# A bound of all attention scores, and a branch to code that subtracts each query's maximum

### What does this kernel compute?

```python
xn = _layernorm(x)
# attention, 32 heads, 4 latent values per key
C_q, C_kv = xn @ Wq_d + bq_d, xn @ Wkv_d + bkv_d
q = (C_q @ W_qk + b_qk).reshape(b, s, 32, 4)
scores = einsum('bqhd,bkd->bhqk', q, C_kv) / sqrt(4)
attn = softmax(scores, axis=-1)
V = (C_kv @ Wv_u + bv_u).reshape(b, s, 32, 128)
s = einsum('bhqk,bkhd->bqhd', attn, V).reshape(b, s, 4096) @ Wo + bo
# feed-forward: base weights, top 2 of 28 gates, low-rank experts of rank 8
g = silu(xn @ base_W.T + lora_out)
x = x + s * g          # x is 4 x 2048 x 4096
```

### What does the change do?

VectorE takes the largest absolute value of the keys and of each query tile. Their products, summed over the latent values of a head by one small matmul (the extra "r", in step 57), bound every score. VectorE compares the largest bound with 64 and writes a flag. Ahead of step 60 TensorE, ScalarE and VectorE each load the flag into a register and branch on it. If it is set they run new code (`large_scores`) that finds each query's maximum over all keys, puts its negative into two spare rows of the query tiles, repeats the 60 steps made so far, and returns. That code lies behind the end of each engine's program, which now ends with a jump over it. The constants take one more small transfer.

```diff
+    LIM = 64.0
+    UG = 60
+    extra_at[UG - 3].append(("r", 0, 0))
+        range_at = {22: (("c", 0),), 23: (("c", 1),), 38: (("q", 4, 0),), 39: (("q", 4, 1),), 43: (("q", 5, 0),),
+                    44: (("q", 5, 1),), 49: (("q", 6, 0),), 50: (("q", 6, 1),), 54: (("q", 7, 0),), 55: (("q", 7, 1),)}
+        for n, u in enumerate((27, 28, 33, 34)):
+            range_at[u] = (("q", n, 0), ("q", n, 1))
@@ TensorE, an extra
+            elif kind == "r":
+                t.wait_ge(v_rs, 5)
+                pair_free(t, e)
+                t.matmul(pair_bank(e, 0)[0:1, 0:32], ones1[:, :], gsum[:, :], start=True, stop=True,
+                         skip_group_check=True).then_inc(p_rng, 1)
@@ TensorE
             for u in range(STEPS):
+                if u == UG:
+                    t.wait_ge(v_flag, 1)
+                    t.br_ne(t.value_load(flag[0:1, 0:1]), 0, on_true="pe_large", on_false="pe_on")
+                    nc.switch_bb("pe_on")
...
+            t.br("pe_end")
+            nc.switch_bb("pe_large")
+            large_scores(t)
+            t.br("pe_on")
+            nc.switch_bb("pe_end")
@@ ScalarE and VectorE: the same branch ahead of step UG, the same jump at the end
@@ VectorE, the extra
+            elif kind == "r":
+                v.wait_ge(p_rng, 1)
+                v.tensor_reduce(gtop[:, :], src[0:1, 0:32], op=ALU.max, axis=AX.X).then_inc(v_top1, 1)
+                v.wait_ge(v_top1, 1)
+                v.tensor_scalar(flag[:, :], gtop[:, :], LIM, None, ALU.is_gt).then_inc(v_flag, 1)
@@ VectorE
-            v.wait_ge(d_small, 16 * 5)
+            v.wait_ge(d_small, 16 * 6)
+            def range_of(piece):
+                if piece[0] == "c":
+                    h = piece[1]
+                    v.wait_ge(*((a_ck, 4), (v_cko, 4))[h])
+                    v.tensor_reduce(gmax[:, h:h + 1], ckv4[:, h * T:(h + 1) * T], op=ALU.max, axis=AX.X,
+                                    apply_absolute_value=True).then_inc(v_rng, 1)
+                else:
+                    _, n, c = piece
+                    v.wait_ge(*((v_q, 2 * n) if n > 0 else (a_q, 2)))
+                    v.tensor_reduce(gmax[:, 2 + 2 * n + c:3 + 2 * n + c], qslot(c, n // 4, n % 4), op=ALU.max, axis=AX.X,
+                                    apply_absolute_value=True).then_inc(v_rng, 1)
+            def ranges():
+                v.wait_ge(v_rng, 18)
+                v.tensor_reduce(gprod[:, 0:8], gmax[:, 2:18].rearrange("p (n c) -> p n c", c=2), op=ALU.max,
+                                axis=AX.X).then_inc(v_rs, 1)
+                v.tensor_reduce(gprod[:, 8:9], gmax[:, 0:2], op=ALU.max, axis=AX.X).then_inc(v_rs, 1)
+                v.wait_ge(v_rs, 3)
+                v.tensor_scalar(gprod[:, 0:8], gprod[:, 0:8], gprod[:, 8:9], None, ALU.mult).then_inc(v_rs, 1)
+                v.wait_ge(v_rs, 4)
+                v.tensor_tensor(gsum.ap().rearrange("p (n j) -> p n j", j=4), gprod[:, 0:8].unsqueeze(2).to_broadcast([128, 8, 4]),
+                                grp.ap().unsqueeze(1).to_broadcast([128, 8, 4]), ALU.mult).then_inc(v_rs, 1)
@@ VectorE, each step: after the step's feed-forward output and extras
+                for piece in range_at.get(u, ()):
+                    range_of(piece)
+                if u == max(range_at):
+                    ranges()
@@ the start
-            for src, dst in ((did, id_f), (dsel2, sel2), (dbias, biasv), (dbqk, bqk), (dbo, bo_f)):
+            for src, dst in ((did, id_f), (dsel2, sel2), (dbias, biasv), (dbqk, bqk), (dbo, bo_f), (dgrp, grp)):
```

More of the change, by code:

```diff
@@ L130, in build @@
     did = nc.dram_tensor("idm", [128, 128], F32, kind="ExternalInput")
+    dgrp = nc.dram_tensor("grp", [128, 4], F32, kind="ExternalInput")
     dwo = nc.dram_tensor("wol", [KT, 128, 16 * 256], F32, kind="ExternalInput")
@@ L160, in build @@
         boh = sbuf("boh", [128, KT], F32)
+        grp = sbuf("grp_f", [128, 4], F32)
+        ones1 = sbuf("ones1", [128, 1], F32)
+        gmax = sbuf("gmax", [128, 18], F32)
+        gprod = sbuf("gprod", [128, 10], F32)
+        gsum = sbuf("gsum", [128, 32], F32)
+        gtop = sbuf("gtop", [1, 1], F32)
+        flag = sbuf("flag", [1, 1], mybir.dt.int32)
         fa = sbuf("fa", [128, 4 * 2 * CH], F16)
@@ L236, in build @@
         v_mo, v_cko = sem("v_mo"), sem("v_cko")
+        v_rng, v_rs, v_top1, v_flag, p_rng = sem("v_rng"), sem("v_rs"), sem("v_top1"), sem("v_flag"), sem("p_rng")
+        g_here, g_sc, g_max, g_neg, g_q, g_exp, g_z = (sem("g_here"), sem("g_sc"), sem("g_max"), sem("g_neg"), sem("g_q"),
+                                                       sem("g_exp"), sem("g_z"))
         small_at = [[] for _ in range(KT)]
@@ L403, in pair_free @@
                 t.wait_ge(v_ka, 2)
+            elif kind == "r":
+                t.wait_ge(v_top1, 1)
             elif kind == "m":
@@ L464, in extra_mms, with large_scores @@
                 mm.then_inc(p_f, 1)
+        def large_scores(t):
+            t.wait_ge(a_exp, 2 * UG)
+            t.wait_ge(g_here, 1)
+            for ti in range(16):
+                q = qslot(ti // 8, (ti // 4) % 2, ti % 4)
+                for j in range(4):
+                    rows = slice(32 * j, 32 * j + 6)
+                    for qb in range(4):
+                        n = ti * 16 + j * 4 + qb
+                        if n > 0:
+                            t.wait_ge(g_max, n)
+                        for k in range(4):
+                            mm = t.matmul(bank(k), q[rows, qb * 128:(qb + 1) * 128], ckv4[rows, k * CH:(k + 1) * CH],
+                                          start=True, stop=True, skip_group_check=True)
+                        mm.then_inc(g_sc, 1)
+                t.wait_ge(g_neg, 2 * ti + 2)
+                for qb in range(4):
+                    mm = t.matmul(bank(4)[:, qb * 128:(qb + 1) * 128], abuf[:, qb * 128:(qb + 1) * 128], id_b[:, :],
+                                  start=True, stop=True, skip_group_check=True)
+                mm.then_inc(g_z, 1)
+                t.wait_ge(g_q, ti + 1)
+            for u in range(UG):
+                c, hf, i2, kt = step(u)
+                if u > 0:
+                    t.wait_ge(g_exp, 2 * u)
+                if 0 < u <= UG - 2:
+                    av_mms(t, u - 1)
+                for j in range(4):
+                    mm = t.matmul(bank(j), ckv4[32 * j:32 * j + 6, kt * 128:(kt + 1) * 128],
+                                  qslot(c, hf, i2)[32 * j:32 * j + 6, :], start=True, stop=True, skip_group_check=True)
+                mm.then_inc(g_sc, 1)
+            t.wait_ge(g_exp, 2 * UG)
         def scores(t, u):
@@ L482, in scores, with av_mms @@
                     mm.then_inc(p_sc, 1)
+        def av_mms(t, u):
+            c, hf, i2, kt = step(u)
+            for j in range(4):
+                mm = t.matmul(bank(6)[32 * j:32 * j + 32, :], kaug[:, kt * 56 + 24 - 8 * i2:kt * 56 + 56 - 8 * i2],
+                              pslot(u, j // 2)[:, (j % 2) * CH:(j % 2 + 1) * CH],
+                              start=(u % 64 == 0), stop=(u % 64 == 63), skip_group_check=True)
+            return mm
         def av(t, u):
-            c, hf, i2, kt = step(u)
-            first, last = u % 64 == 0, u % 64 == 63
             if u == 0:
@@ L491, in av @@
                 t.wait_ge(v_ka, 2)
-            if first and u > 0:
+            if u % 64 == 0 and u > 0:
                 t.wait_ge(v_nd, u // 64)
             t.wait_ge(a_exp, 2 * u + 2)
[L495 to L499, removed]
+            av_mms(t, u).then_inc(p_av, 1)
         def stat_mms(t, x, sq, kt):
@@ L764, in prog_scalar @@
             for u in range(STEPS):
+                if u == UG:
+                    s.wait_ge(v_flag, 1)
+                    s.br_ne(s.value_load(flag[0:1, 0:1]), 0, on_true="act_large", on_false="act_on")
+                    nc.switch_bb("act_on")
                 if u == B_STEP[1] + 2:
@@ L789, in prog_scalar @@
                         tanh(e)
+            s.br("act_end")
+            nc.switch_bb("act_large")
+            for u in range(UG):
+                s.wait_ge(g_sc, 256 + u + 1)
+                for half in range(2):
+                    s.activation(pslot(u, half), bank(2 * half, 2), AF.Exp).then_inc(g_exp, 1)
+            s.br("act_on")
+            nc.switch_bb("act_end")
         def centre(v, c, kt):
@@ L882, in prog_vector @@
             v.memset(ones8[:, :], 1.0).then_inc(v_one, 1)
+            v.memset(ones1[:, :], 1.0).then_inc(v_rs, 1)
             v.memset(latw[:, :], 0.0).then_inc(v_latw, 1)
@@ new lines, in large_scores @@
+            def large_scores():
+                v.memset(abuf[:, 0:CH], 0.0).then_inc(g_here, 1)
+                z = abuf[:, 0:CH].rearrange("p (t j r) -> p t j r", t=4, j=4)
+                for ti in range(16):
+                    for n in range(16 * ti, 16 * ti + 16):
+                        v.wait_ge(g_sc, n + 1)
+                        v.tensor_reduce(tbuf[:, n:n + 1], bank(0, 4), op=ALU.max, axis=AX.X).then_inc(g_max, 1)
```

(21 more changed lines are left out.)

### What did one profiled run look like?

The page is one execution under the profiler, slowest core; times in us unless marked ns, Lnnn a source line. Parts: engine busy times, 40 slices in busy tenths (PEclk is TensorE's granted clock), DMA queues, the critical chain, the costliest instruction groups (busy, mean ns, idle before and its releaser), DMA issues.

```text
span 851.8 us, 15556 instructions; the slowest of 8 cores (843.4 to 851.8 us)
## 1 busy us (share of the span) xinstructions
PE 792.5 (93%) x5584; PEld 294.9 (35%) x5584; DVE 260.1 (31%) x362; ACT 606.1 (71%) x628; POOL 81.4 (10%) x157
## 2 busy tenths in 40 slices
PE   1988999999999999999999999999999999999894
PEld 0333443333333333333333333333333333334342
DVE  1000359943311112111001323231422222236687
ACT  2444366478888897888988778888878888892231
POOL 4236113000000000000000000000000000000000
PEclk9999999999999999999999999999999999999998
DMA  8999999880787777677888868995432354537898
GB/s 122 160 165 163 163 164 162 149 139 15 139 152 131 125 132 130 125 138 135 150 151 158 154 138 156 179 187 141 127 78 40 77 139 92 114 78 191 222 317 289
DMA packets 40041, 123.26 MB, mean 145 GB/s; under 512 B 4096, under 2 KB 5504, under 8 KB 32288
## 3 DMA queue, kind: packets, MB, share of 16 engines
q0 software_dynamic: 21840, 88.55, 62.3%
q1 hardware_dynamic: 18128, 33.71, 12.2%
HBM read 194.01 MB, written 16.78 MB: 247 GB/s over the span
## 4 chain that ended last, share of the span: by engine, by line
PE 74%; DMA 12%; issue 5%; ACT 4%; DVE 4%; POOL 0%; DVEq 0%; ACTq 0%; SPq 0%; POOLq 0%
PE arena L369 48%; PE arena L479 9%; PE arena L496 8%; DMA xb<-xT_own 5%; ACT pbuf L784 4%; DMA xr<-xT_own 4%; DMA bw<-bwl 3%; PE arena L461 2%; PE arena L444 2%; DVE xb L796 1%; PE arena L506 1%; PE arena L514 1%; DMA outT<-xr 1%; DVE tbuf L870 1%; DVE xr L878 1%
## 5 line engine op out<-in xcount | busy, mean ns | idle before, releaser
L784 ACT ACTIVATE pbuf<-arena 128x1024 bf16<-128x1024 f32 x512 | 490.7, 1024 | 97.0 <-PE arena L479 92.2
L369 PE MATMUL arena<-xb,bwr 128*128 128x512 bf16 x1920 | 473.9, 382 | 10.3 <-DVE fb L801 8.0
L369 PEld LDWEIGHTS arena<-xb,bwr 128*128 128x128 bf16 x1920 | 168.7, 98 | 261.8 <-issue 98.0
L801 DVE TENSOR_TENSOR fb<-arena,rstd 128x512 f16<-128x512 f32 x50 | 34.5, 691 | 273.8 <-PE arena L369 273.8
L479 PE MATMUL arena<-q,ckv 6*128 6x512 bf16 x1024 | 110.3, 384 | 4.4 <-ACT pbuf L784 4.0
L496 PE MATMUL arena<-pbuf,kaug 128*32 128x512 bf16 x1024 | 78.8, 384 | 0.0
L479 PEld LDWEIGHTS arena<-q,ckv 6*128 6x128 bf16 x1024 | 29.8, 91 | 118.6 <-issue 117.0
L699 ACT ACTIVATE xsq<-xb 128x1024 bf16<-128x1024 bf16 x32 | 33.7, 1056 | 41.1 <-DMA xb<-xT_own 38.5
L304 POOL DMA_DIRECT2D bwr<-bwl x28 | 14.8, 530 | 427.6 <-PE arena L369 416.9
L870 DVE SCALAR_TENSOR_TENSOR tbuf<-arena,boh,tbuf 128x512 f32<-128x512 f32 x64 | 45.0, 744 | 18.0 <-PE arena L461 18.0
L727 ACT ACTIVATE xsq<-xst 128x1024 bf16<-128x1024 bf16 x32 | 32.6, 1051 | 20.8 <-PE arena L507 11.5
(11 more groups left out here) (139 smaller groups left out, 426.6 us busy)
## 6 DMA issues: line engine op xcount, KB each, us to landing
wor<-wol POOLq DMA_DIRECT2D x32, 1024.0 KB, 14.1
bwr<-bwl POOLq DMA_DIRECT2D x28, 1088.0 KB, 10.8
xr<-xT_own SPq DMA_DIRECT2D x32, 512.0 KB, 7.7
outT<-xr SPq DMA_DIRECT2D x32, 512.0 KB, 6.5
xb<-xT_own POOLq DMA_DIRECT2D x32, 256.0 KB, 18.0
xst<-xT_oth POOLq DMA_DIRECT2D x32, 256.0 KB, 22.6
xst<-la POOLq DMA_DIRECT2D x4, 504.0 KB, 19.9
bwr<-bwl POOLq DMA_DIRECT2D x6, 256.0 KB, 22.9
```

What stands on the lines that cost most here:

```text
L369: return t.matmul(bank(k), w, x, start=(ki == 0), stop=(ki == NKI - 1), skip_group_check=True)
L784: s.activation(pslot(u, half), bank(p, 2), AF.Exp).then_inc(a_exp, 1)
L801: v.tensor_tensor(fslot(mo, c), bank(k), rstd[:, tok(c)], ALU.mult).then_inc(v_f, 1)
```

### How fast was the old version?

| | before |
|---|---|
| time, median of 3 runs (lowest to highest) | 855.39 us (853.29 to 855.93) |
| the profiled execution's own time, and its span | 853.32 us, 851.8 us |
| TensorE (PE) busy | 792.5 us, 93% |
| ScalarE (ACT) busy | 606.1 us, 71% |
| exponentials, L784, 128x1024 | 512, mean 1024 ns |
| VectorE (DVE) busy | 260.1 us, 31% |
| chain that ended last | PE 74%, DMA 12%, issue 5%, ACT 4%, DVE 4% |

### What did the forecast say?

The prediction took TensorE to bound the kernel around step 57, so only its waits or work count. Its terms, 0.1 + 0.3 + 0.2 + 2.0 + 0.2 = 2.8 us, gave 858.2 us, 8 in 10 between 855.2 and 862.5.

### What happened to the run time?

About level: a run takes 0.28% more time than it did.

Over 17 executions the changed kernel took 857.38 us (median), and the kernel before 854.27 us. The ratio is 1.0028, with a 95% interval of 1.0016 to 1.0040: 2.4 us slower (0.0028 x 854.27). A later measurement of the same kernel gave 1.0056 (1.0033 to 1.0079). A few executions, of the kernel before as of the others, were 1 to 13% longer, with the cores of a die at a lower clock; the ratios leave them out (so the first is not the quotient of the two medians), all but one of 868.41 us in that later measurement, which by the medians of what is kept gives 1.0037.

The account below looks back on a forecast made before the run.

Parts of the forecast that it names:

- TensorE sets the pace around the change, ScalarE and VectorE have slack: Around step 57: TensorE busy 19.8 and 20.0 of each 20 us; ScalarE 2 to 4 us to spare, VectorE over 15.
- The reductions are hidden: VectorE's 18 reductions, some 14 us in all, lie in its idle gaps; counted at 0 to 0.3 us.
- The extra r, the one small matmul for the bound, costs 0.5 us: On TensorE: matmul of r and the switch into it about 0.3 us, its turn in the PSUM pairs 0.2 us.
- Loading the flag and branching stop TensorE for 2 us: Load from SBUF into TensorE's register and branch let matmuls run dry: 2 us assumed, 0.5 to 5 possible.
- The prediction's rival: Load and branch finish while queued matmuls still run; only about 0.5 us remains, 855.9 us.
- The wait for the flag: The flag should be ready about two steps early, so waiting for it costs nothing.
- ScalarE pays the same, mostly hidden: ScalarE loads the flag and branches at almost the same moment as TensorE, its cost mostly hidden.
- The jump at the end is covered: VectorE's last operation ends at 848.6 of 851.8 us, giving cover; a slow jump adds at most 1 us.
- The constant's transfer lies under the input loads: At the start, the extra constant transfer is hidden under the input loads.

### Why the prediction came close, and where its steps failed

The forecast was 858.2 us, 2.8 us up. Measured were 857.38 us at a ratio of 1.0028, 2.4 us up. The total held, but by luck: the term that carried it, 2.0 us for loading the flag and branching on TensorE, cost TensorE nothing, and a term that was not in the sum took its place.

**The main cause of the outcome.** The code for large scores is never run, but TensorE's part of it, over a thousand matmuls behind the end of its program, with the jump over them, lengthens the tail: what lies behind the start of the last of the 256 attention steps. Six kernels that had it spent 88.4 to 89.7 us there, five without 86.5 to 87.2 us: 2.4 us by the means (89.3 - 86.9). With branches and jumps kept and no code behind them the kernel took 1.0005 of the time before (0.9989 to 1.0022); with the branches gone and the code kept, out of reach, 1.0049 (1.0030 to 1.0067), where the kernel without branches and code took 1.0019 (1.0002 to 1.0035). TensorE's code alone is enough by the tail, 89.5 us; its ratio, 1.0025 (1.0007 to 1.0043), does not by itself set it apart from 1.0005. Single profiled executions vary: against the kernel before, the changed kernel's first showed 1.4 of the 2.4 us, its second 2.7. How the code acts stays open. VectorE's waits for the residual's transfers in that stage are longer, 12.1 us in place of 9.5. Two more packets of instructions are fetched on each core, the first at the earliest 2.4 us ahead of the end of TensorE's last matmul; TensorE's jump starts 2.3 to 4.0 us ahead of it. Up to that end 1.0 of the 2.4 us is already lost (77.7 against 76.7 us), and half of the further waiting is over. So these fetches and the jump can account for the later 1.4 us at most, and even that was not shown; where the longer program puts tensors in memory is a rival that no run tested.

**TensorE sets the pace around the change, ScalarE and VectorE have slack.** Right: the 0.95 and 1.17 us that TensorE's score matmuls lost in steps 57 and 61 moved all that followed, up to step 138, on every core.

**The reductions are hidden.** Right. They took 16 x 0.676 + 2 x 1.208 = 13.2 us of VectorE (the forecast had 14), and steps 0 to 57 took 136.49 us with and without them.

**The extra r, the one small matmul for the bound, costs 0.5 us.** Mis-sized: it costs 0.83 us (0.95 lost in step 57, 0.12 won back in the next two), alone as in the whole change. The matmul is 0.22 us; the rest is mostly one wait of 0.72 us for ScalarE, since r takes a PSUM pair at a moment when another extra comes right behind it.

**Loading the flag and branching stop TensorE for 2 us.** This step failed. The load takes 0.49 us and the branch 0.09 us in TensorE's sequencer, which is that far ahead of its matmuls: the steps around the branch took 3.79 us, the same as in a kernel without it. The prediction's rival, that load and branch end while queued matmuls run, was right about them. The wait for the flag cost nothing, as forecast: it was written at 306.3 us and read at 310.3 us, and it was clear. How large the bound was, no run shows.

**ScalarE pays the same, mostly hidden.** Wrong in kind. ScalarE's load and branch cost nothing seen, but the branch splits its program, and the load of the activation table that covers tanh, which had stood ahead of the first tanh, moved to the first exponential behind the branch. There it costs TensorE 1.17 us (4.96 against 3.79 us in two steps). In its old place it had cost more: a wait of 1.6 us, and behind it on six of eight cores a stretch at the lower clock (0.59 granted on average over 4 us of the slowest core). The move gives back 1.42 us on the two cores without that stretch, and 2.8 to 3.1 us on the six with it. A tanh of one element put into the kernel before at the same place did the same without any branch: 5.04 us in those two steps, and no stretch at the lower clock on any core. Its whole time was not clear of noise (0.9993, interval 0.9977 to 1.0008). The Trainium skill, "ScalarE activation tables: per-element evaluation and per-set limits", section "Table sets in the compiler and the runtime", says that the back end places table loads per block; by that rule a branch can move one, and the trace agrees: the load of 1.28 us stood at the head of the new block in every kernel in which ScalarE branched, and ahead of the first tanh in each of those without branch and without the extra tanh.

So the sum of the 256 steps was, on a core with the stretch before, r 0.83, table load 1.17 minus 3.0, and 0.76 in small losses (0.04, 0.2, 0.35 and 0.17 in four places): about -0.2 us. On the two cores without it the loop grew by 1.3 us. The median core went from 593.9 to 593.6 us, the mean of the cores from 593.7 to 594.1. The small losses of 0.2 and 0.17 came only where r and the early table load were together. That of 0.35 in step 191 also came without the early load, and did not come in the kernel that wrote the constant on the chip; it is not explained.

**The jump at the end is covered.** Right for what it was asked, wrong in what it left out. ScalarE's and VectorE's jumps take 0.04 and 0.05 us, and the end comes 3.2 us behind VectorE's last operation as before. TensorE's takes 6.56 us, against 0.19 us over an empty block, and is over at 846.5 us, while VectorE works on to 850.1 us. The Trainium skill, "Runtime: NRT & Kernel Launch", section "Instruction fetch mechanics", says that a taken branch out of the pages held makes the engine wait for a fetch; by that rule the jump is slow when there is code to leap over, and the trace agrees for TensorE, with 4.6 to 8.2 us on the cores of the changed kernel's second profile; VectorE's jump over its own block of 256 reductions and more shows no such wait. The forecast asked only whether the jump itself is on the path, not whether a longer program makes the last stage longer.

**The constant's transfer lies under the input loads.** Right as far as shown: without it the kernel took 1.0040 of the time before, not less than the changed one.

### What carries over to other kernels?

Price a rare path by the code that it adds, and not only by its branch: here loading the flag and branching were free on TensorE, and code never run cost 2.4 us in a tail where VectorE waits for transfers. To find this, build the kernel with the branch and without the code, and with the code and without the branch. A branch on ScalarE can move a table load, so look for the load in the trace after any change of control flow; where a load stands ahead of a function that the pacing engine waits for, a tiny call of that function at a slack moment moves it. When a total comes out as forecast, lay the steps of both traces side by side before believing the sum.

### What did the runs show of the hardware?

- A load of one word from SBUF into a register took 0.47 to 0.54 us on the three engines, a branch not taken 0.04 to 0.09 us, and TensorE's matmuls went on meanwhile.
- TensorE's jump over code that is not run took 4.1 to 8.2 us in the six kernels that had it, over nothing 0.19 us. VectorE's over its own code took 0.05 us.
- Waits of TensorE of 1.6 and 0.5 us close together were followed by 1.2 GHz on most cores but not all: in the same stretch of 9 us six cores had a mean granted clock of 0.81 and two 1.00. A wait of 0.79 us in step 61 was not followed by it on any.
- The table load took 1.28 us, and the next exponential began 0.02 us behind it.
